# Local transformer: the two mask products taken from different halves of the array's rows

## The chip, the core and the metric

The kernel runs on one core of a Trainium2 chip. The metric is device time of one execution in microseconds; the kernel before took 2793.79 us (median of three runs, 2793.58 to 2794.2). A core has five engines that run side by side and meet at semaphores: TensorE (PE in the rows; its weight loads are PEld), VectorE (DVE), ScalarE (ACT), GpSimd (POOL) and SyncE (SP), which issues DMAs. TensorE multiplies weights that stand in an array of 128 rows and 128 columns with a moving operand. The contraction runs over the rows. A product whose operands occupy 64 partitions uses 64 rows of the array only.

## The reference

Four blocks of attention and feed-forward over x of 32 sequences, 64 tokens and 128 features. The change is in the last one, a local transformer of depth 6 with 16 heads of 64, rotary positions and windows of 32. Its attention, cut to what matters:

```
sim  = einsum('bhwie,bhwje->bhwij', bq, bk2) * 8.0
mask = (it < jb) | (it > jb + w) | (jb == -1)
sim  = where(mask, -finfo.max, sim)
attn = softmax(sim)
out  = einsum('bhwij,bhwje->bhwie', attn, bv2)
```

Every layer ends with a gated feed-forward. The kernel computes the scores of a whole sequence of 64 tokens, so the windows and the causal order are one 64x64 mask, the same for all sequences and heads: 0 where a key is seen, -1e30 elsewhere.

## The kernel before

The eight stages run one after the other; `local_transformer` is the last. Tokens are cut into 16 tiles of 128 (two sequences each), and a unit n is one tile in one layer: 6 layers x 16 tiles = 96 units. Four tiles make a group for the feed-forward, so the work between units depends on r = n % 4.

Each engine has its own list of steps, in the order written out by hand, and the functions wait on counted semaphores. In step n TensorE does, in this order (`step`, under `@block.tensor`):

- `compare(n)`: waits until qT and kT of unit n are copied (`qk_copied`) and the bank psD is read (`pT_ready`). Then two mask products (L1224) write the mask into the two banks of psD, 512 columns each, and `scores` (L621) adds q k to it: 32 products of 64x64, which the trace shows as 64 matmuls, two passes each since they are f32. They use the array in four quarters, and both halves of its rows.
- `weigh_values(n-1)` (L635), which in r = 2 also waits for ScalarE's `rstd_logged` (L1466).
- `project_qk(n+2)` (L1216) and `project_values(n)` (L1232), then a piece of the feed-forward (L1305, L1313) by r.
- `turn(n+1, 0)`, `turn_p(n)`, `turn(n+1, 1)` (L1259, L1266): transposes; ScalarE then copies qT, pT and kT (L1428, L1510) for the next step.
- at the end of r = 0 and r = 2 the output projection `project_out` (L1277), of r = 1 `variance` (L1290), of r = 3 nothing.

Behind the scores VectorE takes the row maximum (L1585) and subtracts it (L1588), ScalarE takes exp (L1487), VectorE sums (L1597) and goes on to the rotary products of unit n+2 (L1539, L1542), for which the second turn waits. GpSimd multiplies p by the reciprocal sum (L1404).

The mask product is an identity trick: the weights are the mask (`maskT`, 128x128, bf16), the moving operand is a row of 64x64 identities (`eyes`, 128x512, in both halves of the partitions). The mask stands in rows 0 to 63 of `maskT`; rows 64 to 127 are zero, so that a product over all 128 rows gives the mask once.

Of the kernel before, what the change touches and what calls it, by code (L numbers as in the profile page):

```python
# [21 lines left out]
P = 128  # L22
B, S, D = 32, 64, 128
# [3 lines left out]
GRP = 512  # L27
# [51 lines left out]
class Kernel:  # L79
# [12 lines left out]
    def sig(self, name):  # L92
        return self.signals[name]
# [519 lines left out]
def scores(nc, ps, qT, kT, start):  # L613

    for pair in range(HP // 2):
        for b in range(SPT):
            for hp, out in ((pair, 0), (pair + HP // 2, 1)):
                for h2 in range(2):
                    rows, at = slice(h2 * S, h2 * S + S), hp * P + b * S
                    to = S * (h2 ^ out)  # L620
                    last = nc.tensor.matmul(ps[to:to + S, at:at + S], qT[rows, at:at + S], kT[rows, at:at + S],  # L621
                                            start=start, stop=True, skip_group_check=not start)
    return last
# [490 lines left out]
def local_transformer(k, out):  # L1114

    nc, x, ident, d = k.nc, k.x, k.ident, k.dram
# [9 lines left out]
    with ExitStack() as ctx:  # L1126
# [6 lines left out]
        gains, rotary, maskT, eyes, mean_of, centre = k.gains, k.rotary, k.maskT, k.eyes, k.mean_of, k.centre  # L1133
# [13 lines left out]
        psA, psB, psC, psD = [k.ps(ctx, f"lt_ps{n}", [P, 1024]) for n in "ABCD"]  # L1147
# [27 lines left out]
        with nc.Block() as block:  # L1175
# [29 lines left out]
            def _(pe):  # L1205
# [14 lines left out]
                def compare(n):  # L1220
                    pe.wait_ge(*sig("qk_copied").got(2 * n + 2))
                    pe.wait_ge(*sig("pT_ready").got(n))
                    for c in range(2):
                        nc.tensor.matmul(psD[:, c * GRP:(c + 1) * GRP], maskT[:], eyes[:], start=True, stop=False,  # L1224
                                         skip_group_check=True)
                    scores(nc, psD, qT, kT, False).then_inc(sig("s_ready").sem, 1)

# [127 lines left out]
                def step(n, r, g):  # L1355
                    if is_unit(n):
                        compare(n)
                    if is_unit(n - 1):
                        weigh_values(n - 1)
                    if is_unit(n + 2):  # L1360
                        project_qk(n + 2, 0)
                        project_qk(n + 2, 1)
                    if is_unit(n):
                        project_values(n)
                    before_q(n, r, g)
                    if is_unit(n + 1):
                        turn(n + 1, 0)
                    if is_unit(n):
                        turn_p(n)
                    if is_unit(n + 1):  # L1370
                        turn(n + 1, 1)
                    at_end(n, r, g)
# [755 lines left out]
def layout(i):  # L2128
# [51 lines left out]
    a["of_parity"] = ((rows[:, None] % S == 0) & (rows[:, None] // S == rows // S)).astype(mybir.dt.np(BF16))  # L2180
    a["lens"] = c(f["_lenS2"].reshape(NT, SPT).T)
    a.update(local_layout(f))
    a["down"] = np.arange(-EXPERTS, 0).astype(np.float32)
    a["eps"] = np.full((P, 1), LN_EPS, np.float32)
# [3 lines left out]
def local_layout(f):  # L2188

    c = np.ascontiguousarray  # L2190
    a = {"L3_Wqkv": f["L3_ffn_Wqkv"], "L3_Wo": f["L3_ffn_Wo"], "L3_W1": f["L3_ffn_W1"]}
    a["L3_W2b"] = np.concatenate([f["L3_ffn_W2"], f["L3_ffn_b2"][:, None, :]], axis=1)
    swap = lambda t: np.concatenate([t[..., DH // 2:], t[..., :DH // 2]], axis=-1)
    q, kk = f["L3_ffn_q_scale"], f["L3_ffn_k_scale"]
    a["L3_gains"] = c(np.stack([q, swap(q), kk, swap(kk)], axis=1))
    vecs = np.zeros((f["L3_ffn_b1"].shape[0], P, 2 * FT + 2), np.float32)
    for which in range(2):
        for m in range(FT):
            rows = min(P, FF - m * P)
            vecs[:, 0:rows, which * FT + m] = f["L3_ffn_b1"][:, which * FF + m * P:which * FF + m * P + rows]  # L2200
    vecs[:, :, 2 * FT], vecs[:, :, 2 * FT + 1] = f["L3_ffn_ln_g"], f["L3_ffn_ln_b"]
    a["L3_vecs"] = vecs

    half = np.arange(0, DH, 2, dtype=np.float32)
    t = np.arange(S, dtype=np.float32)
    freqs = t[:, None] * (1.0 / 10000.0 ** (half / DH))[None, :].astype(np.float32)
    grow = ((half + 0.4 * DH) / (1.4 * DH))[None, :].astype(np.float32) ** ((t - S // 2) / (WINDOW // 2))[:, None]
    cos, sin = np.cos(freqs), np.sin(freqs)
    two = lambda lo, hi: np.concatenate([lo, hi], axis=1)
    tables = [two(cos * grow, cos * grow), two(-sin * grow, sin * grow),  # L2210
              two(cos / grow, cos / grow), two(-sin / grow, sin / grow)]
    a["rotary"] = c(np.tile(np.stack(tables, axis=1), (SPT, 1, 1)).astype(np.float32))
    i, j = np.arange(S)[:, None], np.arange(S)[None, :]
    seen = (j <= i) & (i <= j + WINDOW) & (j >= (i // WINDOW - 1) * WINDOW)
    maskT = np.zeros((P, P), np.float32)
    maskT[0:S, :] = np.tile(np.where(seen, 0.0, -1e30).T, (1, 2))
    a["maskT"] = maskT.astype(mybir.dt.np(BF16))
    a["eyes"] = np.tile(np.eye(S, dtype=np.float32), (2, GRP // S)).astype(mybir.dt.np(BF16))
    a["mean_of"] = np.full((P, P), 1.0 / D, np.float32)
    a["centre"] = (np.eye(P) - 1.0 / D).astype(np.float32)  # L2220
    return a
# [15 lines left out]
```

## Time and profile before

| What | Value |
| --- | --- |
| Median of three runs | 2793.79 us |
| The profiled execution's own time | 2795.37 us |
| Its span | 2793.6 us |
| TensorE matmul busy | 2443.7 us, 87% |
| TensorE weight loads busy | 1675.3 us, 60% |
| VectorE, ScalarE, GpSimd busy | 66%, 61%, 37% |
| Mask products (L1224) | 192 weight loads, 96 matmuls recorded |
| First and last of them | 1255.0 us and 2732.7 us |

The profile is one execution. Busy time is summed over the span; an engine that waits shows idle time, and the row of the instruction behind the wait names in brackets how long it was and which instruction ended it. A matmul's recorded duration holds the way through the array as well as its stream of columns, and one starts before the last has ended; the pace is read from starts. Some matmul records are missing: of each pair of mask products one.

### The profile page before, as it was taken

Reading aid. Unit: us, or ns where it says so; the run is one execution under the profiler, and the core shown is the slowest. Engines: PE = TensorE matmul, PEld = TensorE weight load, DVE = VectorE, ACT = ScalarE, POOL = GpSimd, SP = SyncE. Lnnn points to the kernel's source line nnn. Section 1 sums busy time; section 2 is a strip of 40 time slices with the busy share of each in tenths; the row PEclk is TensorE's granted clock in tenths of the full one; section 3 lists DMA queues with packets and bytes.
Section 4 is the critical chain, followed back from the end, with each engine's and each line's share of the span. In section 5 each row is a group of like instructions: output and inputs, shape, how many; then the busy total and the mean of one; then the engine's idle time right before and its main releaser. Section 6 shows DMA issues by size and latency. Waiting matters only on the chain.

```text
span 2793.6 us, 61396 instructions
## 1 busy us (share of the span) xinstructions
PE 2443.7 (87%) x25312; PEld 1675.3 (60%) x25408; DVE 1840.1 (66%) x2552; ACT 1698.0 (61%) x2105; POOL 1040.5 (37%) x609
## 2 busy tenths in 40 slices
PE   5999799966786997648999999999999999999986
PEld 3899577745564554425665666566656666666553
DVE  6888411144685334357788878887888788878872
ACT  4566433322333112337888888888888888888873
POOL 0000000000000000027676766676767666767650
PEclk9999799986897998759999999999999999999998
DMA  4000110002000000000001000100100010000000
GB/s 135 2 2 2 35 35 1 0 0 70 0 0 1 1 0 0 0 16 2 2 2 34 9 2 2 34 9 2 34 9 2 2 34 9 2 2 2 2 5 12
DMA packets 34494, 35.67 MB, mean 13 GB/s; under 512 B 8368, under 2 KB 29510, under 8 KB 33350
## 3 DMA queue, kind: packets, MB, share of 16 engines
q1 hardware_dynamic: 33092, 31.99, 3.8%
q8 instruction: 186, 3.05, 0.4%
q14 instruction: 60, 0.49, 0.1%
q10 hardware_dynamic: 1156, 0.14, 0.0%
HBM read 31.07 MB, written 1.05 MB: 11 GB/s over the span
## 4 chain that ended last, share of the span: by engine, by line
POOL 29%; issue 25%; PE 1%; POOLq 0%; ACT 0%; DVE 0%
POOL lt_rotated L1382 15%; POOL lt_scaled L1388 7%; POOL lt_p L1404 6%; POOL lt_xs L1396 1%; PE lt_psC L1305 1%; PE lt_psC L1313 0%; POOLq L1387 0%; PE lt_psC L1277 0%; ACT lt_gl L1452 0%; DVE lt_hT L1558 0%; POOLq L1381 0%; POOLq L1175 0%; PE lt_psD L1266 0%; PE lt_psC L1322 0%; DVE x_rows L1619 0%
## 5 line engine op out<-in xcount | busy, mean ns | idle before, releaser
L1388 POOL TENSOR_TENSOR lt_scaled<-lt_rotated,lt_norms 128x1024 f32<-128x1024 f32 x192 | 371.5, 1956 | 337.7 <-ACT lt_norms L1446 337.7
L1382 POOL TENSOR_TENSOR lt_rotated<-lt_straight,lt_crossed 128x1024 f32<-128x1024 f32 x192 | 451.2, 2370 | 34.5 <-DVE lt_crossed L1542 34.5
L705 POOL COPY na_kv_u<-ctxT_sb 128x512 f32 (+1 forms) x8 | 4.9, 614 | 884.7 <-SPq L696 840.4
L1404 POOL TENSOR_TENSOR lt_p<-lt_p,lt_rsum 128x1024 f32<-128x1024 f32 x96 | 182.7, 1903 | 112.0 <-DVE lt_rsum L1599 111.9
L1548 DVE TENSOR_REDUCE lt_norm_sums<-lt_squares 128x32 f32<-128x2048 f32 x96 | 218.3, 2274 | 0.0
L1847 DVE SCALAR_TENSOR_TENSOR x_rows<-psY,route_weights,x_rows 128x128 f32 (+1 forms) x256 | 72.1, 344 | 214.7 <-PE psY L1803 214.1
L1828 ACT ACTIVATE hT<-psH,w_l_b 128x512 f32<-128x512 f32 x160 | 109.8, 687 | 168.2 <-PE psH L1793 167.4
L1216 PE MATMUL lt_psA<-bank,lt_xs 128*128 128x512 f32 x384 | 195.6, 633 | 4.6 <-POOL lt_xs L1396 3.3
L1585 DVE TENSOR_REDUCE lt_rmax<-lt_psD 128x16 f32<-128x1024 f32 x96 | 117.6, 1225 | 107.2 <-PE lt_psD L621 107.2
L1232 PE MATMUL lt_psD<-bank,lt_xs 128*128 128x512 f32 x384 | 180.7, 593 | 2.6 <-DVE lt_p L1588 2.6
L1216 PE MATMUL lt_psB<-bank,lt_xs 128*128 128x512 f32 x384 | 181.6, 595 | 0.4 <-issue 0.4
L1597 DVE TENSOR_REDUCE lt_rsum<-lt_p 128x16 f32<-128x1024 f32 x96 | 116.8, 1216 | 87.8 <-ACT lt_p L1487 87.8
L1277 PE MATMUL lt_psC<-lt_oT,bank 128*128 128x256 f32 x768 | 173.8, 379 | 0.9 <-ACT lt_gl L1452 0.9
L1305 PE MATMUL lt_psC<-lt_xn,lt_w 128*128 128x512 f32 (+1 forms) x288 | 143.7, 623 | 14.5 <-ACT lt_xn L1478 4.3
L1435 ACT COPY lt_oT<-lt_psC 128x1024 f32<-128x1024 f32 x96 | 96.4, 1004 | 94.9 <-PE lt_psC L635 94.9
L1277 PEld LDWEIGHTS lt_psC<-lt_oT,bank 128*128 128x128 f32 x768 | 142.2, 190 | 19.0 <-issue 1.7
L1428 ACT COPY lt_qT<-lt_psA 128x1024 f32<-128x1024 f32 x96 | 97.2, 1012 | 63.9 <-PE lt_psA L1259 63.0
L1216 PEld LDWEIGHTS lt_psB<-bank,lt_xs 128*128 128x128 f32 x384 | 73.8, 192 | 94.7 <-issue 94.7
L1259 PEld LDWEIGHTS lt_psA<-ident_sb,lt_scaled 128*128 128x128 f32 x768 | 89.5, 141 | 67.4 <-issue 62.6
L1232 PEld LDWEIGHTS lt_psD<-bank,lt_xs 128*128 128x128 f32 x384 | 72.8, 190 | 93.7 <-issue 90.9
L635 PE MATMUL lt_psC<-lt_pT,lt_v 64*64 64x64 f32 x6144 | 111.9, 220 | 18.7 <-ACT lt_rstd L1466 11.7
L1496 ACT COPY lt_v<-lt_psD 128x1024 f32<-128x1024 f32 x96 | 97.4, 1014 | 50.1 <-PE lt_psD L1232 50.1
(303 smaller groups left out, 5813.2 us busy)
## 6 DMA issues: line engine op xcount, KB each, us to landing
bank<-in_L_Wqkv SPq DMA_DIRECT2D x6, 1536.0 KB, 8.3
bank<-in_L_Wo SPq DMA_DIRECT2D x6, 512.0 KB, 10.1
bank<-in_L_ffn_w SPq DMA_DIRECT2D x1, 2048.0 KB
lt_w<-in_L_W SPq DMA_DIRECT2D x6, 341.0 KB
w_l_W<-in_L_ffn_W SPq DMA_DIRECT2D x3, 512.0 KB, 6.6
ctxT_sb<-in_ctxT SPq DMA_DIRECT2D x1, 1024.0 KB, 8.3
w_l_w<-in_L_ffn_W SPq DMA_DIRECT2D x2, 512.0 KB
out_x<-x_rows SPq DMA_DIRECT2D x4, 256.0 KB, 2.3
```

The source lines that it names most:

```text
L635: last = nc.tensor.matmul(ps[h2 * S:h2 * S + S, to:to + S], v[rows, at:at + S], pT[rows, of_p:of_p + S], start=True, stop=True)
L1216: last = nc.tensor.matmul(ps[:, c * GRP:(c + 1) * GRP], seen_by(n), wqkv[l % 2][:, at:at + GRP], start=True, stop=True)
L1232: last = nc.tensor.matmul(psD[:, c * GRP:(c + 1) * GRP], seen_by(n), wqkv[layer_of(n) % 2][:, at:at + GRP], start=True, stop=True)
L1277: last = nc.tensor.matmul(psC[:, GRP:GRP + 2 * P], wo[g // NG % 2][:, h, :], oT[pair % 2][:, h, :], start=(h == 0), stop=(h == HP - 1))
L1305: last = nc.tensor.matmul(psC[0:rows, which * GRP:(which + 1) * GRP], w1[l % 2][:, at:at + rows], xn[:], start=True, stop=True)
L1382: nc.gpsimd.tensor_tensor(rotated[:, which, :], straight[:, which, :], crossed[:, which, :], ALU.add).then_inc(sig("qk_rotated").sem, 1)
L1388: nc.gpsimd.tensor_tensor(v3(scaled[:, which, :], H), v3(rotated[:, which, :], H), cols(norms[:, which * H:(which + 1) * H]), ALU.mult).th ...
L1404: nc.gpsimd.tensor_tensor(v3(p[:], H), v3(p[:], H), cols(rsum[:]), ALU.mult).then_inc(sig("p_ready").sem, 1)
L1548: nc.vector.tensor_reduce(norm_sums[:, :, 0], squares[:].rearrange("p w (h e) -> p (w h) e", h=H), AX.X, ALU.add).then_inc(sig("norms_summ ...
L1585: nc.vector.tensor_reduce(rmax[:], v3(psD[:], H), AX.X, ALU.max).then_inc(sig("max_ready").sem, 1)
L1597: nc.vector.tensor_reduce(rsum[:], v3(p[:], H), AX.X, ALU.add).then_inc(sig("sum_ready").sem, 1)
L1828: nc.scalar.activation(hT[:, e % 2, m, :], psH[:, (e * tiles + m) % HB, :], ACT.Gelu, bias=b1[:, e * tiles + m:e * tiles + m + 1]).then_in ...
```

## The change

The first of the two mask products takes its weights and its moving operand from partitions 0 to 63, the second from 64 to 127. The mask is stored in both halves, so each product over 64 rows gives the same mask as before. Each still has 128 columns of weights and 512 of moving data, and writes the bank it wrote before. On all five engines the instructions stand in the same order as before; only the operands of these two per unit differ. All lines behind L1224 are one further down in the changed kernel.

```
-                        nc.tensor.matmul(psD[:, c * GRP:(c + 1) * GRP], maskT[:], eyes[:], start=True, stop=False,
+                        rows = slice(c * S, (c + 1) * S)
+                        nc.tensor.matmul(psD[:, c * GRP:(c + 1) * GRP], maskT[rows], eyes[rows], start=True, stop=False,
                                          skip_group_check=True)
                     scores(nc, psD, qT, kT, False).then_inc(sig("s_ready").sem, 1)
...
-    maskT = np.zeros((P, P), np.float32)
-    maskT[0:S, :] = np.tile(np.where(seen, 0.0, -1e30).T, (1, 2))
+    maskT = np.tile(np.where(seen, 0.0, -1e30).T, (2, 2)).astype(np.float32)
     a["maskT"] = maskT.astype(mybir.dt.np(BF16))
```

## Rows read from the trace of the kernel before

**Rows 1.** The page: the chain that ended last, by engine.

```profile
POOL 29%; issue 25%; PE 1%; POOLq 0%; ACT 0%; DVE 0%
```

**Rows 2.** Busy time by stretch: start and end, length, then as headed.

```profile
core 0: us, PE busy (x) PEld busy (x) DVE busy (x) ACT busy (x) POOL busy (x), PEclk, DMA share, GB/s
...
1290.00:2720.00 1430.00, 1346.55 (x16362) 866.46 (x16456) 1157.58 (x1333) 1180.44 (x1347) 980.31 (x550) 1.00 0.03 10
```

**Rows 3.** Waits, 1260 to 2720 us: total us, times, longest us.

```profile
DVE lt_rmax L1585 <- PE lt_psD L621: 102.8, 94, 3.6
...
PE lt_psD L1224 <- ACT lt_kT L1428: 45.6, 47, 1.4
...
PE lt_psC L635 <- ACT lt_rstd L1466: 11.7, 23, 0.5
```

**Rows 4.** Instructions of L1224 and L621: count, ns least/median/most.

```profile
L1224 PEld LDWEIGHTS lt_psD<-lt_eyes,lt_maskT x192: 95/98/117, 1255.0 to 2732.5; 128*128 128x128 bf16 x192
L1224 PE MATMUL lt_psD<-lt_eyes,lt_maskT x96: 379/379/634, 1255.4 to 2732.7; 128*128 128x512 bf16 x96
...
L621 PE MATMUL lt_psD<-lt_kT,lt_qT x6144: 218/218/366, 1255.9 to 2734.0; 64*64 64x64 f32 x199
```

**Rows 5.** In order of time, r = 0: start us, us, engine, line, count.

```profile
1809.11 0.11 PEld L1224 LDWEIGHTS lt_psD<-lt_eyes,lt_maskT 128*128 128x128 bf16 x2 [1.38 <-ACT lt_kT L1428]
...
1809.65 1.02 PEld L621 LDWEIGHTS lt_psD<-lt_kT,lt_qT 64*64 64x64 f32 x64 [0.42 <-issue]
1809.65 1.16 PE L621 MATMUL lt_psD<-lt_kT,lt_qT 64*64 64x64 f32 x64
...
1813.39 1.06 ACT L1487 ACTIVATE lt_p<-lt_p 128x1024 f32<-128x1024 f32 x1 [0.35 <-DVE lt_p L1588]
...
1816.17 1.90 POOL L1404 TENSOR_TENSOR lt_p<-lt_p,lt_rsum 128x1024 f32<-128x1024 f32 x1
...
1819.52 1.04 PE L1266 MATMUL lt_psD<-ident_sb,lt_p 128*128 128x128 f32 x8
...
1820.73 1.06 PE L1259 MATMUL lt_psB<-ident_sb,lt_scaled 128*128 128x128 f32 x8 [0.18 <-DVE lt_crossed L1542]
```

**Rows 6.** The same, r = 1, and busy time by stretch (columns of rows 2).

```profile
1824.22 1.03 PE L1277 MATMUL lt_psC<-lt_oT,bank 128*128 128x256 f32 x4
...
1824.87 0.31 PEld L1224 LDWEIGHTS lt_psD<-lt_eyes,lt_maskT 128*128 128x128 bf16 x2
...
1825.30 0.38 PE L1224 MATMUL lt_psD<-lt_eyes,lt_maskT 128*128 128x512 bf16 x1
...
1825.61 1.02 PEld L621 LDWEIGHTS lt_psD<-lt_kT,lt_qT 64*64 64x64 f32 x64 [0.42 <-issue]
...
1825.10:1838.90 13.80, 13.75 (x174) 8.47 (x174) 11.68 (x14) 8.31 (x11) 10.49 (x6) 1.00 0.10 27
```

**Rows 7.** In order of time, r = 2, behind the scores.

```profile
1842.53 0.69 PE L635 MATMUL lt_psC<-lt_pT,lt_v 64*64 64x64 f32 x31 [0.51 <-ACT lt_rstd L1466]
...
1845.24 1.06 ACT L1487 ACTIVATE lt_p<-lt_p 128x1024 f32<-128x1024 f32 x1
```

**Rows 8.** In order of time, r = 3, behind the scores.

```profile
1861.43 1.06 ACT L1487 ACTIVATE lt_p<-lt_p 128x1024 f32<-128x1024 f32 x1 [0.55 <-DVE lt_p L1588]
```

**Rows 9.** Products of 128 and 64 rows in turn; then one height throughout (L1803).

```profile
904.10 0.48 PE L1903 MATMUL gated_psY<-w_l_W2t,gated_hT 64*128 64x128 f32 x2
...
904.93 0.48 PE L1903 MATMUL gated_psY<-w_l_W2t,gated_hT 64*128 64x128 f32 x2
...
904.10 0.29 PEld L1903 LDWEIGHTS gated_psY<-w_l_W2t,gated_hT 64*128 64x128 f32 x2
...
L1903 PEld LDWEIGHTS gated_psY<-w_l_W2t,gated_hT x256: 182/184/186, 904.1 to 1082.1; 64*128 64x128 f32 x128
...
L1803 PE MATMUL psY<-bank,hT 128*128 128x128 f32 x1024 | 118.8, 275 | 0.0
```

**Rows 10.** In order of time: loads of 64x128, from both halves in turn.

```profile
1113.38 0.97 PEld L740 LDWEIGHTS na_psO<-na_pT,na_v 64*128 64x128 f32 x16 [0.60 <-ACT na_pT L788]
```

## The prediction

> **What bounds the kernel now.** I read the page first. TensorE is the busiest of the five engines, but the chain that ended last runs through GpSimd and "issue", not through the mask products [rows 1]. The page averages eight stages, so I went on to the busy time by stretch: the changed line runs only in the last stage, and in its steady part (1290 to 2720 us) TensorE is busy for 1346.55 of 1430 us, at a granted clock of 1.00, the 2.4 GHz level [rows 2]. That leaves 83 us in which TensorE waits, and the next engine, ScalarE, is busy for 166 us less than it.
>
> The table of waits then says what TensorE waits for. More than half of it, 45.6 us, is the mask product waiting for kT, which ScalarE copies; and 94 times VectorE waits for the scores that follow [rows 3]. The line itself: 192 weight loads and 96 matmuls recorded, so one product of each pair is missing [rows 4]. The rows of time show which: TensorE goes on 0.31 us after the recorded product, which is one product's stream and a little, so it is the second.
>
> A step is one of 96 units, and the work between units repeats every four (r = n % 4). I read one period in order of time; the unit after the mask products differs by what stands before and behind them:
>
> - r = 0: TensorE stands idle for 1.38 us until kT comes, then mask, then scores. Behind them VectorE's chain (maximum, subtract, ScalarE's exp, sum, the rotary parts) ends in a turn for which TensorE waits 0.18 us; ScalarE's exp waits 0.35 us for VectorE, so ScalarE isn't late [rows 5].
> - r = 1: the output projection (L1277) runs straight into the mask products. TensorE is then busy for 13.75 of 13.80 us [rows 6]. It is the bound itself.
> - r = 2: the wait is for kT again, but behind the scores TensorE waits 0.51 us for ScalarE's rstd (L1466), and the exp starts with no idle ahead of it: ScalarE, started by kT, is late [rows 7].
> - r = 3: as r = 1 ahead of the products, as r = 0 behind them; the exp waits 0.55 us for VectorE [rows 8].
>
> **The change, part by part.** No instruction is added, dropped or moved; the mask constant stays 128x128 in bf16, so its load costs the same. Two matmuls in each of 96 units change from all 128 rows of the array to 64 rows each, one in either half. Four prices follow.
>
> *The stream.* In r = 1 the first mask load (1824.87) stands where the last of four projection matmuls starts, and the second product at 1825.30 [rows 6]. Between them lie the stream of that matmul and of the first product: 0.215 us each. Today two of them run one behind the other. In halves of the rows they can run side by side. The scores already do this: 64 matmuls of 64x64 start within 1.16 us less the 0.22 us of the last [rows 4, 5], 0.015 us apart, though they go to both row halves of both banks. The nearest row to the new shape is L740: 16 loads of 64x128 weights take 0.97 us [rows 10]. Of two such loads in one and the same half the second starts 0.107 us behind the first (0.29 less 0.184, L1903) [rows 9]; sixteen in a row would take 1.8 us. The eight pairs take (0.97 - 0.19)/7 = 0.111 us each. So pairs of this shape go together, the second a few ns behind. I take one stream for both.
>
> *Leaving for the scores.* From the recorded product to the first load of the scores are 0.31 us [rows 6]: the stream of 0.215 and 0.095 us more. This stays, as the scores keep their 64x64 shape.
>
> *Entering.* This is what speaks against the change. The two output products of the two-expert stage alternate between 128 and 64 rows: each is two passes, and from one 64-row product to the next, 904.10 to 904.93, four passes take 0.83 us, so two take 0.415 [rows 9]. The same 128x128 shape without alternation takes 118.8/1024 = 0.116 us each [rows 9], 0.23 for two. So each change of height costs about 0.19 us, which fits 0.095 as above and a load of some 0.1 us that isn't hidden. After the change, r = 1 and r = 3 pay an entry that they don't pay today. In r = 0 and r = 2 the array has stood idle by then, and I charge nothing but the load.
> The Trainium skill, TensorEngine Tiling (Array Packing), section Tiling Modes, says that changing the tiling mode, not merely the tile, drains the engine; the alternating rows agree, with 0.2 us. Without that rule the sum below would be 15.4 us, with it 9.8.
>
> *The load that is not hidden.* The two mask loads at 1809.11 cover 0.11 us together with 0.098 each [rows 4, 5]: the second starts about 0.013 us after the first. That is a full-height bf16 load. The trace has no 64-row one; the bounds are 0.013 us and the 0.107 us of the f32 load with 64 rows [rows 9]. I take 0.02 us, with the few ns of the second product in it, since type and column count are those of the mask load.
> The Trainium skill, the same page, section Restrictions, takes quick weight loading away from column tiling; these products keep all 128 columns, so by it the load stays quick; no run here shows it for 64 rows.
>
> Now the sums, from the first mask load or the last matmul before it to the first load of the scores:
>
> - r = 0: 1809.65 - 1809.11 = 0.54 now; then 0.02 + 0.215 + 0.095 = 0.33. It gains 0.21 us. The exp's 0.35 us of idle cover it, so VectorE's chain and the turn behind it move by all of it.
> - r = 1 and r = 3: 1825.61 - 1824.87 = 0.74 now; then 0.215 + 0.095 + 0.02 + 0.215 + 0.095 = 0.64. Each gains 0.10 us. In r = 1 TensorE is the bound; in r = 3 VectorE's chain is, and it starts at the scores.
> - r = 2: the scores come 0.21 us earlier and nothing behind them does, since TensorE waits for rstd and VectorE for exp, and both hang on kT through ScalarE. TensorE's wait of 0.51 us becomes 0.72.
>
> Per four units 0.41 us; 24 times, 9.8 us. What is gained in r = 3 and r = 0 reaches the next wait for kT, since that copy follows a turn that moves with it. GpSimd's product of p with the reciprocal starts without idle in r = 0, so it won't come earlier; it ends at 1818.07, 1.4 us ahead of the turn of p that needs it [rows 5], and that covers it.
> The profiled execution took 2795.37 us, its span 2793.6 and 1.77 around it; less 9.8 that is 2785.6. The median of the three runs is 2793.79, 0.06% lower; less 9.8 it gives 2784.0, which I predict.
>
> **The rivals.**
>
> 1. *Entry costs nothing.* If a change from 128 to 64 rows with all 128 columns kept lets the small bf16 load pass while the projection still streams, r = 1 and r = 3 gain 0.21 each: 24 x 0.64 = 15.4 us, 2778.4. For it: full-height bf16 loads are hidden there today. Against: the alternating pair keeps its 128 columns as well and pays [rows 9].
> 2. *The load is long.* If a 64-row bf16 load takes what the f32 one does, 0.115 us with the second's few ns stand in place of 0.02: r = 0 gains 0.115, r = 1 and r = 3 0.005, in all 24 x 0.125 = 3.0 us, 2790.8.
> 3. *Nothing reaches the end.* If VectorE or ScalarE holds the step in r = 0, 1 and 3 too, the time stays at 2793.8. For it: the chain that ended last names GpSimd and "issue" [rows 1], and r = 2 does just this. Against: the exp's idle of 0.35 and 0.55 us, and TensorE without a gap in r = 1.
> 4. *The halves don't run side by side, and the kernel gets slower.* The place is the second product. If it starts d after the entry, the four units gain 0.47 - 3d; the change loses from d = 0.157 us on. If the second product streams only after the first, d is 0.235, and r = 1 and r = 3 lose 0.115 each: 24 x 0.235 = 5.6 us, 2799.4. With the long load as well (d = 0.322) r = 0 loses 0.09 and the others 0.20: 11.9 us, 2805.7. For it: no product of 512 columns with 64 rows stands in the trace. Against: the pairs of L740 and the scores.
>
> **How the numbers follow.** Forecast 0.58, rival 1 0.10, rival 2 0.12, rival 3 0.12, rival 4 0.08. The forecast's own range is 2781 to 2788, half of an entry either way. The whole range runs from 2776 (rival 1 and a little) to 2794 (rival 3); it leaves out rival 4 and about 0.08 of tails. Below 2788.2 is faster by over 0.2%, about what a measurement of this kernel tells from no change: forecast and rival 1, 0.68. Rivals 2 and 3 and the mild end of 4 are within it, 0.26; the rest, 0.06, is slower.
>
> **What would show each step.** The mask loads should read 64x128, two of them close together also in r = 1 and r = 3. From first mask load to first scores load I expect 0.33 us in every unit; 0.55 would say that the products don't overlap, 0.42 that the load is long. In r = 1 and r = 3 the first mask load should stand some 0.31 us behind the start of the last projection matmul, not at it; if it stands at it, entry is free. The wait for rstd (11.7 us over 23 units) should grow to about 16.5 us; if it doesn't, r = 2 passes its gain on, 24 x 0.21 = 5 us more. The whole is wrong if the steps from r = 0 to the next don't get shorter by 0.2 us with the scores that much earlier.

## The result and the profile after

The changed kernel takes 2782.94 us (median of six runs, 2779.59 to 2785.79), the kernel before 2794.0 in the runs beside it. The ratio is 0.9956, 95% interval 0.9943 to 0.9969: 8.7 to 15.9 us less, where 9.8 were forecast. A second set gave 2782.62 and 0.996 (0.9947 to 0.9974). The profiled execution took 2785.79 us, its span 2784.0; against the span before it lost 9.6 us.

The page says nothing of the reason: TensorE is busy for 88% of the span, against 87%, and the chain that ended last runs through GpSimd as before. The line itself does [rows 4].

```profile
L1225 PEld LDWEIGHTS lt_psD<-lt_eyes,lt_maskT x192: 92/93/102, 1255.5 to 2723.2; 64*128 64x128 bf16 x192
L1225 PE MATMUL lt_psD<-lt_eyes,lt_maskT x192: 386/387/607, 1255.5 to 2723.2; 64*128 64x512 bf16 x192
```

These are the instructions of the mask products in the changed kernel (count, then ns least/median/most). The shape reads 64x128, and now both products of a pair are recorded. In order of time (start us, us, engine, line), r = 0 answers to [rows 5]:

```profile
1804.42 0.10 PEld L1225 LDWEIGHTS lt_psD<-lt_eyes,lt_maskT 64*128 64x128 bf16 x2 [1.38 <-ACT lt_kT L1429]
...
1804.43 0.39 PE L1225 MATMUL lt_psD<-lt_eyes,lt_maskT 64*128 64x512 bf16 x2 [1.14 <-ACT lt_kT L1429]
...
1804.75 1.02 PEld L621 LDWEIGHTS lt_psD<-lt_kT,lt_qT 64*64 64x64 f32 x64 [0.23 <-issue]
```

Two products of 0.387 us each cover 0.39 us together: they run side by side, the second load 0.003 us behind the first. From the first mask load to the first scores load it is 0.33 us by these rows (0.322 as the median over the stage), where it was 0.54. In r = 1, answering to [rows 6]:

```profile
1817.17 3.19 PE L1278 MATMUL lt_psC<-lt_oT,bank 128*128 128x256 f32 x14
...
1820.29 0.10 PEld L1225 LDWEIGHTS lt_psD<-lt_eyes,lt_maskT 64*128 64x128 bf16 x2 [0.33 <-issue]
```

Fourteen projection matmuls at 0.216 us put the last at 1819.98; the mask load stands 0.31 us behind it, not at it. That is the entry. And r = 2, answering to [rows 7]:

```profile
1837.52 1.16 PE L635 MATMUL lt_psC<-lt_pT,lt_v 64*64 64x64 f32 x64 [0.73 <-ACT lt_rstd L1467]
```

TensorE's wait for rstd grew from 0.51 to 0.73 us: the gain of r = 2 ends there. In the waits (total us, times, longest us) from 1260 to 2700 us, against [rows 3]:

```profile
PE lt_psD L1225 <- ACT lt_kT L1429: 34.7, 46, 1.3
...
PE lt_psC L635 <- ACT lt_rstd L1467: 16.0, 22, 0.7
```

The fall of TensorE's wait for kT from 45.6 to 34.7 us is no gain. Before, the first product of each pair isn't recorded, and the idle time runs on to the second. The weight loads wait for kT as long as before, 1.38 us in r = 0.

**Steps.** Whole times scatter by several us from execution to execution, so I also measured the step from one unit's first scores load to the next one's, in each profile, and took the change against before as the median over the 22 steps of each kind (r to the next). One round of four is a group; 24 rounds make the stage. These figures are worked out from the starts of the loads in the traces; the timed column is the ratio of each set, in us of the kernel before. Outside these steps the executions differ by several us: in the kept profiles the stage's first scores stand anywhere from 1251.4 to 1258.0 us, behind code that no change touches.

| Kernel | r 0 to 1 | 1 to 2 | 2 to 3 | 3 to 0 | 24 rounds | timed, us (95%) |
| --- | --- | --- | --- | --- | --- | --- |
| changed | -0.106 | -0.215 | +0.107 | -0.215 | -10.3 | -12.3 (-15.9 to -8.7) |
| e1 same half | +0.104 | -0.003 | +0.108 | -0.005 | +4.9 | +2.2 (-0.3 to +4.8) |
| e2 r = 0 | +0.001 | 0 | 0 | -0.216 | -5.2 | -3.9 (-6.4 to -1.4) |
| e3 r = 1, 3 | -0.109 | 0 | -0.108 | -0.001 | -5.2 | -9.5 (-12.6 to -6.1) |
| e4 r = 2 | +0.003 | -0.215 | +0.215 | -0.002 | 0 | 0 (-2.5 to +2.5) |
| e5 ahead of kT | -0.024 | -0.538 | +0.428 | -0.538 | -16.1 | -19.0 (-22.9 to -15.4) |
| e6 quarters | -0.237 | -0.265 | +0.106 | -0.350 | -17.9 | -19.0 (-22.6 to -15.1) |
| e7 both | -0.318 | -0.293 | +0.135 | -0.377 | -20.5 | -23.5 (-27.1 to -19.6) |
| e8 ahead, full height | +0.084 | -0.502 | +0.502 | -0.538 | -10.9 | -13.7 (-17.3 to -9.8) |

A step that ends at r = 2 holds that unit's earlier scores, and the step behind gives them back: -0.215 and then +0.215 in e4. So r = 2 is read over both. In e7 the first scores load of r = 1 and r = 3 stands 0.21 us ahead of its matmul, under the mask products, which shifts that row's single columns against each other; its sum over the round is not touched.

### The profile page after: what moved, and what is told of

Read it like the earlier page. It is cut to its first block, busy times and chain, and to the rows that moved or that the text cites. A ratio compares the mean times of both kernels' runs of the same rounds, so it can differ in the third digit from the quotient of the medians.

```text
span 2784.0 us, 61492 instructions
## 1 busy us (share of the span) xinstructions
PE 2443.1 (88%) x25408; PEld 1669.4 (60%) x25408; DVE 1842.8 (66%) x2552; ACT 1698.1 (61%) x2105; POOL 1040.9 (37%) x609
## 4 chain that ended last, share of the span: by engine, by line
POOL 29%; issue 25%; PE 1%; POOLq 0%; ACT 0%; DVE 0%
POOL lt_rotated L1383 15%; POOL lt_scaled L1389 7%; POOL lt_p L1405 6%; POOL lt_xs L1397 1%; PE lt_psC L1306 1%; PE lt_psC L1314 0%; POOLq L1388 0%; PE lt_psC L1278 0%; ACT lt_gl L1453 0%; DVE lt_hT L1559 0%; POOLq L1382 0%; POOLq L1175 0%; PE lt_psD L1267 0%; PE lt_psC L1323 0%; DVE x_rows L1620 0%
## 5 line engine op out<-in xcount | busy, mean ns | idle before, releaser
L635 PE MATMUL lt_psC<-lt_pT,lt_v 64*64 64x64 f32 x6144 | 111.6, 220 | 22.9 <-ACT lt_rstd L1467 16.7
## 6 DMA issues: line engine op xcount, KB each, us to landing
bank<-in_L_Wo SPq DMA_DIRECT2D x6, 512.0 KB, 10.4
```

Source lines behind the costliest of these rows:

```text
L635: last = nc.tensor.matmul(ps[h2 * S:h2 * S + S, to:to + S], v[rows, at:at + S], pT[rows, of_p:of_p + S], start=True, stop=True)
```

## The experiments

My theory is that of the prediction: two streams become one (0.216 us), r = 1 and r = 3 pay for a change of the array's shape on the way in, r = 2 passes nothing on. The rivals are that 64 rows are cheaper by themselves, that the gain is spread evenly, and that entry is free.

**e1: both products from one half.** The entry stays, the overlap goes.

```
-                        rows = slice(c * S, (c + 1) * S)
+                        rows = slice(0, S)
```

> Both mask products take rows 0 to 63, so each is 64 rows high but they can't run side by side. My theory (the gain is the overlap of the two streams, less one entry of 0.31 us where the projection runs straight into them): from first mask load to first scores load 0.54 us in every unit, as before; in r = 1 and r = 3 the first mask load stands 0.31 us behind the last projection matmul, so 0.85 us to the scores against 0.74 before. 24 x 2 x 0.11 = 5.3 us slower than before: 2799 us. Rival (a product of 64 rows is cheaper by itself, for instance because fewer rows drain sooner): 0.33 us from load to load and about 2783 us, as with different halves.

Measured 2797.53 us against 2794.62, ratio 1.0008 (0.9999 to 1.0017). In order of time, r = 1:

```profile
1821.55 0.60 PE L1225 MATMUL lt_psD<-lt_eyes,lt_maskT 64*128 64x512 bf16 x2
...
1821.55 0.11 PEld L1225 LDWEIGHTS lt_psD<-lt_eyes,lt_maskT 64*128 64x128 bf16 x2 [0.33 <-issue]
1822.08 1.02 PEld L621 LDWEIGHTS lt_psD<-lt_kT,lt_qT 64*64 64x64 f32 x64 [0.42 <-issue]
```

Two products from one half cover 0.60 us instead of 0.39, and the scores load comes 0.53 us behind the first mask load instead of 0.32. The steps lose 0.104 and 0.108 us where a projection stands ahead (forecast 0.11) and nothing elsewhere. The timed interval (-0.3 to +4.8) holds 0, has the 4.9 of the steps at its edge and lies below the 5.3 that were forecast. It leaves out the 2783 of the rival: 64 rows by themselves bring nothing. The gain is the different halves.

**e2, e3, e4: one kind of unit at a time.** The other units take full-height products, with the mask in both halves.

```
-                        rows = slice(c * S, (c + 1) * S)
+                        rows = slice(c * S, (c + 1) * S) if n % TPG in (0,) else slice(0, P)
```

(with (1, 3) in e3 and (2,) in e4)

> Different halves only in the units with r = 0 (behind idle time); the other units have full-height products as before (with the mask doubled in the rows, which leaves masked keys masked). My theory: r = 0 passes on its whole 0.216 us, 24 x 0.216 = 5.2 us faster than before: 2788.6 us. Rival (the gain is spread evenly over the four kinds of unit, 11 us over 96 units): 2.8 us faster, 2791.2. Rival (VectorE or ScalarE holds r = 0): no change, 2793.8.

> Different halves only in the units with r = 1 and r = 3 (behind the output projection, no idle time). My theory: each gains 0.216 of stream and pays 0.308 - 0.216 + ... in all 0.74 to 0.63 us from the last projection matmul to the scores, so 0.107 each, 48 x 0.107 = 5.1 us faster than before: 2788.7 us. Rival (entry costs nothing in time, the loads merely stand later in the profile): 48 x 0.216 = 10.4 us faster, 2783.4. Rival (r = 0 brings all): no change, 2793.8.

> Different halves only in the units with r = 2. My theory: the scores come 0.216 us earlier there and nothing behind them does, since TensorE then waits for rstd and VectorE for the exp, both started by kT on ScalarE: the wait for rstd grows from 0.51 to 0.73 us, and the time stays at 2793.8 us, within 1 us. Rival (even spread): 2.8 us faster, 2791.2. Rival (r = 2 passes its gain on): 5.2 us faster, 2788.6.

e2 took 2791.3 us, e4 2794.38. By the steps e2 gains its 0.216 in r = 0 alone, 5.2 us; the timed 3.9 (1.4 to 6.4) holds that, but doesn't tell it from the even spread of 2.8. e4 is the cleaner one: no time gained (within 2.5 us), while its scores come 0.216 us earlier. Its rows of r = 2:

```profile
1839.70 0.10 PEld L1225 LDWEIGHTS lt_psD<-lt_eyes,lt_maskT 64*128 64x128 bf16 x2 [1.16 <-ACT lt_kT L1429]
1840.02 1.02 PEld L621 LDWEIGHTS lt_psD<-lt_kT,lt_qT 64*64 64x64 f32 x64 [0.23 <-issue]
```

The scores stand 0.32 us behind the load, and the wait for rstd takes what was won, here too 0.73 us:

```profile
1841.91 0.29 PE L635 MATMUL lt_psC<-lt_pT,lt_v 64*64 64x64 f32 x5 [0.73 <-ACT lt_rstd L1467]
```

The even spread (2.8 us) lies just outside that interval, and the steps decide against it: each gain stands in the units that have the change.

e3 took 2785.95 us, 9.5 us (6.1 to 12.6) less, where 5.1 were forecast; free entry would give 10.4. The steps say 0.108 and 0.109, entry paid, and their 5.2 lie below the interval. So I ran e3 again, with the changed kernel and e2 beside it.

> Different halves in r = 1 and r = 3 only, once more. The first time the median fell by 8.7 us where the steps between the scores of its profile account for 5.2. If that excess is scatter of the single executions outside the regular steps, the median now lies near 5 us below before (2789.4), or at least the interval holds it. If r = 1 and r = 3 have a gain that the profile's steps don't show, it is 8 to 9 us again (2786).

> The changed kernel once more, beside the two partial ones. By the steps between the scores it gains 10.3 us: about 2784. If r = 1 and r = 3 have 3.5 us more than the steps show, it is at 2780.5 or below.

> Different halves in r = 0 only, once more: by the steps 5.2 us less than before, 2789.4; the first time it was 3.3 us less. If the difference is scatter, it comes nearer to 5.2 with the interval round it.

The r = 1, 3 kernel took 2787.51 us, ratio 0.9973 (0.9963 to 0.9983): 7.5 us less (4.8 to 10.3). That holds the 5.2 of the steps, in this profile again -0.106 and -0.110, but also the 8 to 9 us of the other reading. The changed kernel took 2782.62, between the two expectations, and its interval (7.3 to 14.8 us less) holds both. The r = 0 kernel took 2790.86 (0.9986, 0.9977 to 0.9995), no nearer to its 5.2 than the first time. The two parts give 11.4 us together, the whole 11.2. So the split stays: by the timings r = 1 and r = 3 bring some 2 us more than their steps (4 in the first set), r = 0 some 1 us less.

The kept profiles show the same split, and where a part of it lies. From the first unit's scores to the last unit's, the stage is 6.7 us shorter than before in both profiles of the r = 1, 3 kernel, and 2.9 and 3.1 us in the two of the r = 0 kernel. Of what r = 0 lacks against its 5.2, more than half stands in one step, the one into the last group. It is 1.40 and 1.01 us longer than the same step before, where the others of its kind are 0.22 shorter, and the granted clock is 0.91 and 0.93 in it. In both profiles of the r = 1, 3 kernel it is as long as before, and the clock is 1.00 as before. Over all executions the mean granted clock is 0.9413 in both sets of the r = 1, 3 kernel, 0.9395 and 0.9400 in those of the r = 0 kernel, and 0.9401 and 0.9402 in those of before beside them. So the clock goes the same way as the split. That it makes all of it is not shown: no run holds it fixed, and the r = 2 kernel, at 0.9390, is no slower than before. Free entry is ruled out by the rows, not by the times.

**e5 to e8: what is left of the products.** If the theory holds, two further pieces can go. In r = 0 the products can run while TensorE waits for kT, as they need only pT read out of the bank; and with the products cut into quarters of the array, the scores' own shape, the 0.095 us of leaving should vanish.

```
-                    pe.wait_ge(*sig("qk_copied").got(2 * n + 2))
                     pe.wait_ge(*sig("pT_ready").got(n))
                     for c in range(2):
...
+                    pe.wait_ge(*sig("qk_copied").got(2 * n + 2))
                     scores(nc, psD, qT, kT, False).then_inc(sig("s_ready").sem, 1)
```

This is the move, in e5 (on the changed kernel), e7 and e8 (on the kernel before). The quarters of e6 and e7, in which each quarter of a bank is written from the row half that its scores use:

```
-                        rows = slice(c * S, (c + 1) * S)
-                        nc.tensor.matmul(psD[:, c * GRP:(c + 1) * GRP], maskT[rows], eyes[rows], start=True, stop=False,
-                                         skip_group_check=True)
+                        for b in range(SPT):
+                            rows, to = slice((b ^ c) * S, (b ^ c) * S + S), slice(b * S, (b + 1) * S)
+                            nc.tensor.matmul(psD[to, c * GRP:(c + 1) * GRP], maskT[rows, to], eyes[rows], start=True,
+                                             stop=False, skip_group_check=True)
```

> The changed kernel with its two mask products put ahead of the wait for kT (they need only that pT has been read out of the bank). My theory: in r = 0 they run in TensorE's idle time, and the scores start 0.05 us behind kT instead of 0.54 (before) or 0.37 (changed kernel); ScalarE's exp had 0.35 us of idle there and starts 0.10 us ahead of its forerunner's recorded end when it is late, so about 0.45 of the 0.54 us pass on; r = 1 and r = 3 gain 0.107 as in the changed kernel, r = 2 nothing. 24 x (0.45 + 0.21) = 16 us faster than before: 2778 us. Rival (in r = 0 ScalarE lets through only what the changed kernel has already, 0.21): no change against it, 2783.

> The changed kernel with each mask product cut in two by columns, so that four products of 64x64 go to the quarters of the array that the scores use; nothing is moved ahead. My theory (0.095 us behind every pair is the price of the other tile shape): the scores follow with no change of shape, so that from first mask load to first scores load about 0.23 us remain of 0.322; entry stays at 0.31. r = 0, 1 and 3 gain 0.09 more each: 24 x 0.27 = 6.5 us less than the changed kernel, 2776.5 us. Rival (the 0.095 us are the end of the stream in any shape, or the 64-column load is slow): 0.32 us or more from load to load, 2783 us or above.

> Both: four quarter products, ahead of the wait for kT. My theory: r = 0 as with the move alone (0.45 of 0.54 us pass on), r = 1 and r = 3 as with the quarters alone (0.107 + 0.09 = 0.20 each): 24 x (0.45 + 0.40) = 20 us faster than before, 2773.5 us. Rival (shape costs nothing): 2778 as with the move alone.

> The kernel before, full-height products, moved ahead of the wait for kT, and nothing else. My theory: r = 0 passes on 0.45 us, r = 1 and r = 3 nothing, since kT has been there for 2 us when TensorE comes to them, r = 2 nothing: 24 x 0.45 = 10.9 us faster than before, 2783 us, the same as the changed kernel by another way. Rival (the wait for kT isn't what the products stand behind, or ScalarE holds r = 0 at once): 2793.8.

e5 took 2775.03 us. The products now stand in the wait, r = 0:

```profile
1797.42 0.39 PE L1224 MATMUL lt_psD<-lt_eyes,lt_maskT 64*128 64x512 bf16 x2 [0.24 <-ACT lt_pT L1511]
1798.33 1.16 PE L621 MATMUL lt_psD<-lt_kT,lt_qT 64*64 64x64 f32 x64 [0.52 <-ACT lt_kT L1429]
```

The scores wait for kT themselves, with nothing in between. They come 0.54 us earlier (the step that ends at r = 0): 0.05 us behind kT instead of 0.59, where the expectation counted 0.54 from the mask load. The exp of the same unit now starts with no idle ahead of it, where it had 0.35 us:

```profile
1802.15 1.06 ACT L1488 ACTIVATE lt_p<-lt_p 128x1024 f32<-128x1024 f32 x1
```

So 16.1 us over 24 rounds, as forecast, is what remains once ScalarE's exp has become the late one there; the timed 19.0 us (15.4 to 22.9) hold them. e8, the same move with full-height products, took 2781.47 us: 10.9 us by the steps, as forecast, so the move alone is worth as much as the changed rows alone, though each hides part of the other in r = 0.

e6 took 2774.21 us. In order of time, r = 1:

```profile
1817.06 0.41 PE L1226 MATMUL lt_psD<-lt_eyes,lt_maskT 64*64 64x512 bf16 x4
1817.30 1.10 PE L621 MATMUL lt_psD<-lt_kT,lt_qT 64*64 64x64 f32 x64
...
1817.06 0.11 PEld L1226 LDWEIGHTS lt_psD<-lt_eyes,lt_maskT 64*64 64x64 bf16 x4 [0.33 <-issue]
1817.08 1.18 PEld L621 LDWEIGHTS lt_psD<-lt_kT,lt_qT 64*64 64x64 f32 x64
```

Four products cover 0.41 us, the first scores weights load while they stream, and the first scores matmul stands 0.24 us behind the first product (forecast 0.23). From first mask load to the end of the scores it is 1.34 us, against 1.49 in the changed kernel (1804.42 to 1805.91) and 1.70 before, both in r = 0. That is 0.15 us more where I expected 0.09: 0.08 ahead of the first scores matmul (0.324 to 0.242 us), and 0.06 within the scores, whose first weights are loaded ahead (0.94 to 0.88 us from their first matmul to their last). Entry is unchanged, 0.33 us of idle.

e7 has both and took 2771.48 us, ratio 0.9916 (0.9903 to 0.993): it beats both kernels, by 11 us the changed one. Its r = 0:

```profile
1798.17 0.41 PE L1225 MATMUL lt_psD<-lt_eyes,lt_maskT 64*64 64x512 bf16 x4 [0.32 <-ACT lt_pT L1512]
1799.09 1.16 PE L621 MATMUL lt_psD<-lt_kT,lt_qT 64*64 64x64 f32 x64 [0.50 <-ACT lt_kT L1430]
```

Over the changed kernel the move alone brings 5.8 us by the steps, the quarters alone 7.6, both together 10.2. The 3.2 that are missing from the sum are what the quarters bring in r = 0 (24 x 0.135), where the products are now hidden.

## Why the prediction was right

- *The stream.* Forecast: one stream for two, the second a few ns behind. Measured: 0.39 us for two of 0.387; e1 without the overlap 0.60. Right, and read off pairs of 64 moving columns in another stage [rows 10].
- *Leaving.* 0.095 us in the forecast, 0.094 before, 0.10 in the changed kernel; e6 shows that it belongs to the change of shape, as some 0.025 are left when the shape stays (0.240 us from the first product to the first scores matmul, less the stream). The Trainium skill, TensorEngine Tiling (Array Packing), section Tiling Modes, says that a change of mode, and not a change of tile alone, drains the engine; the 0.10 and 0.025 us agree.
- *Entering.* Forecast 0.31 us behind the start of the last projection matmul, measured 0.308. In r = 0 and r = 2 nothing, as supposed: the load follows kT by 0.05 us, as before.
- *The load.* 0.02 us with the second product; measured 0.004 from the first load to its product and 0.003 to the second load, some 0.01. Rival 2 (0.107) is out. In e1, where both loads go to the same half, the second starts 0.015 us behind the first, as at full height before, and not 0.107 as the f32 loads of 64 rows. The Trainium skill, TensorEngine Tiling (Array Packing), section Restrictions, says that column tiling disables quick weight loading; these loads keep all 128 columns, and their 0.015 us agree.
- *What passes on.* 0.216 in r = 0, 0.107 in r = 1 and r = 3, 0 in r = 2, each shown by e2 to e4 in the steps. Forecast 0.21, 0.10 and 0: 9.8 us against 10.3 by the steps.
- *The sum.* The forecast lies inside the measured interval. The timed 11 to 12 us are 1 to 2 more than the steps explain. The other runs differ too: e5, e7 and e8 by 2.8 to 3.0 us more, e6 by 1.1, e3 by 4.3 and 2.3, e1 by 2.7 less of a loss, and e2 the other way, by 1.3 in both sets. That part of the measured change has no step of the forecast behind it. For r = 0 against r = 1 and r = 3 it goes with the granted clock, as far as two profiles each can tell; for the others the cause stays open: e5, e7 and e8 have the mean clock of before (0.9402 to 0.9404, 0.9402 before).

Two readings of the prediction were off without touching the sum. The 45.6 us for kT hold the unrecorded first product, 0.23 us in each of 47 units, so some 35 of the 72 us that are then left wait for kT: about half and not more. And its last sign, that the whole is wrong if the step from r = 0 to the next isn't shorter by 0.2 us, named the wrong step. From the scores of r = 0 to those of r = 1 its own sum gives 0.10, and 0.106 was measured; the 0.215 of r = 0 stand in the step that ends there.

The rivals: entry free (1) and the long load (2) fall by the rows; nothing reaches the end (3) holds for r = 2 alone; no overlap (4) is what e1 builds, and there it is slower by the steps, though by less than a timing tells.

## What to carry to other kernels

Price a change to TensorE by the piece of the period in which it stands: the same 0.216 us of stream was worth 0.216 behind idle time, 0.107 where a product of another shape ran straight into it, and nothing where another engine's chain started at the same signal. When a small product prepares a bank for tiled products, give it their tile shape, so that the array changes shape once. And put it ahead of every wait that it doesn't need.

## What the runs showed of the hardware that I had not expected

The granted clock makes part of the scatter. In the step into the last group TensorE stands idle for 1.89 us until VectorE's x_rows; four matmuls follow that take 1.98 us in the profile of before and 3.68 in that of the changed kernel:

```profile
2678.28 1.98 PE L1305 MATMUL lt_psC<-lt_xn,lt_w 128*128 128x512 f32 x4 [1.89 <-DVE x_rows L1619]
```

```profile
2667.79 3.68 PE L1306 MATMUL lt_psC<-lt_xn,lt_w 128*128 128x512 f32 x4 [1.89 <-DVE x_rows L1620]
```

The busy time by stretch of the two (length, then PE, PEld, DVE, ACT, POOL, granted clock, DMA share, GB/s), before and changed:

```profile
2678.30:2681.90 3.60, 3.43 (x69) 1.87 (x70) 0.05 (x1) 3.53 (x6) 1.30 (x1) 1.00 0.28 77
```

```profile
2667.80:2671.40 3.60, 3.60 (x5) 1.06 (x6) 0.00 (x0) 3.47 (x5) 1.29 (x1) 0.53 0.28 77
```

The clock was granted at 1.00 (2.4 GHz) in one and fell to 0.53, almost wholly the 1.2 GHz level, in the other, behind the same idle time. The step that holds it is 1.59 us longer than before in the changed kernel's first profile, and 0.10 us shorter than before in its second one. So within one kernel it comes and goes from execution to execution. The same four matmuls take 3.28 us in the first profile of the r = 0 kernel and 1.98 in that of the r = 1, 3 kernel, behind the same 1.89 us; the fall stands in both profiles of the former and in neither of the latter. Whether the change bears on where it falls, two profiles each can't tell.
